# Attention layers: the output quads turned in 32x32 blocks on VectorE instead of on TensorE, and the small work moved between slots

## The chip, the cores and the metric

The kernel runs on one core of one Trainium2 chip. The metric is the device time of one execution in microseconds. Engines are named as in the profile: PE is TensorE (its weight loads are PEld), DVE is VectorE, ACT is ScalarE, POOL is GpSimd, and SP is the sync engine, which issues the DMAs.

## The reference

A token embedding, an attention over source embeddings and a gate come first (called the tower here, untouched by the change). Then come four attention layers on 16 sequences of 512 tokens, width 128, 8 heads, and at the end one more projection and a norm. The four layers are what the change touches:

```python
def layer(xc, p):
    wq, wk, wv, rw, wo, bob, dw, g1, bn1, w1, bb1, w2, bb2 = p
    B, S, D = xc.shape
    H = rw.shape[0]
    F = D // (2 * H)
    qs = (xc @ wq.T).reshape(B, S, H, 2, F)
    ks_ = (xc @ wk.T).reshape(B, S, H, 2, F)
    scores = jnp.einsum('bqhif,bkhif->ibhqk', qs, ks_) * F ** (-0.5)
    atts = jax.nn.softmax(scores, axis=-1)
    att = atts[0] - dw * atts[1]
    vs = (xc @ wv.T).reshape(B, S, H, D // H)
    o = jnp.einsum('bhqk,bkhe->bqhe', att, vs)
    o = o / jnp.sqrt(jnp.mean(o * o, axis=(-2, -1), keepdims=True) + RMS_EPS) * rw
    xa = (o.reshape(B, S, D) @ wo.T + bob) * (1.0 - dw)
    xc = xa + xc
    h = _layernorm(xc, g1, bn1)
    h = jax.nn.gelu(h @ w1.T + bb1, approximate=False)
    xc = h @ w2.T + bb2 + xc
    return (xc, None)
```

Each head has two softmaxes, so there are 16 groups of queries and keys. The mean of squares runs over all 128 numbers of a token.

## The kernel before

An **item** is one sequence in one layer, and there are 64. Item `it` runs 64 **slots** n = 0 to 63 on PE, ACT and DVE. They do three things at once: the attention of item `it`; the score maxima of item `it + 1`; and small work for the rest (the tail of item `it - 1`: output norm, output projection, layer norm, MLP; the end of the MLP of item `it - 2`; the projections of item `it + 2`).

In a slot PE makes one score tile s_ps (`score`, 128 queries x 512 keys of the next item), of which DVE takes the row maximum (`maximum`, L576), and one transposed tile st_ps (`score_t`, L301), of which ACT takes the exponential into `probs` (`exps`, L477). Each kind has three PSUM buffers, so PE can be three tiles ahead at most. The two kinds use different halves of the rows of the array. In the eight slots of `EXTRA` there are two st tiles, so the st tiles end eight slots early, and slots 56 to 63 have an s tile alone. After each four st tiles `weigh_values` (L325) multiplies four groups of `probs` by the values into the one PSUM buffer `o_ps`, 32 columns of the array each. Four such steps fill a **quad** (4 of the 16 groups), so an item has four quads.

The output path of a quad: ACT copies `o_ps` to SBUF (`copy_quad`, which frees `o_ps`), PE turns it with four 128x128 transposes into the one PSUM work buffer (`turn_quad`, L334; slots 36, 39 and 57, and slot 15 of the next item), and DVE divides by the sums of the exponentials (`normalise`, L588 and L593). In the next item POOL combines the two softmaxes and squares (`combine`, L746 to L759), DVE sums the squares (slot 24), POOL takes the root (`root_mean`), PE turns the result (`turn_o`, slot 22), ACT scales it, PE projects it (`project_o`, slot 28), and DVE adds it (`add_attention`, slots 29 and 30), followed by `statistics` (31) and `moments` (32). POOL makes `xn` (`norm_x`), PE turns it (`turn_h`, 41), then come four `up` products (43, 47, 50, 53), a Gelu on ACT at the end of the item with a table load on each side of it, four `down` products in the item after (3, 6, 9, 12), and `add_mlp` on DVE (13). `turn_x` (18) and two `project` (25 and 33) make the q and k of item `it + 2`; POOL splits each into three bf16 parts (`split_projection`), and SP writes these to DRAM six times each (`stage_operand`, L198) and reads them back in four parts (`load_operands`, L209), of which the first is needed at slot 0 of the next item. `move_maxima` carries the maxima over DRAM into the q operands in two halves.

The order on each engine is written out by hand, in these slots. Waits are semaphores, and each engine does its instructions in order.

## Time and profile before

| | before |
|---|---|
| median of 3 runs (lowest to highest) | 4395.19 us (4384.24 to 4400.96) |
| profiled execution | 4392.96 us |
| its span, first to last instruction | 4391.1 us |
| mean granted clock of TensorE | 0.939 of full speed |
| PE busy, share of the span | 92% |
| DVE busy | 79% |
| ACT busy | 76% |
| POOL busy | 43% |

A share of busy time is a mean over the whole span. The tower takes about the first 600 us and the last projection some 150 us at the end; the 64 items lie between. The ends of matmuls are modelled, so two rows of PE can overlap, and what an operation costs PE is read from one start to the next start. A row of the timeline with x3 holds three instructions of a kind in a run.

### The profile page before, as it was taken

The numbers are of one execution on the slowest core, as the hardware profiler recorded it, in microseconds if no ns is written. First come the engines' busy times: TensorE is split into PE (matmuls) and PEld (weight loads), VectorE is DVE, ScalarE is ACT, GpSimd is POOL, SyncE is SP. The second block draws the span as 40 slices with busy tenths as digits, with TensorE's granted clock in tenths as the row PEclk, the third lists the DMA queues.
The fourth block names the chain that finished last, engine by engine and source line by source line (L and its number), as shares of the span: only waits on it lengthen the run. The fifth ranks groups of instructions, "written<-read, shape, count | busy, mean of one in ns | idle before, by whom it ended". The sixth has DMA issues, their size and how long they took to land. (4 is left out here: it accounts for less than half of the span.)

```text
span 4391.1 us, 78360 instructions
## 1 busy us (share of the span) xinstructions
PE 4030.3 (92%) x24466; PEld 1446.0 (33%) x24466; DVE 3454.8 (79%) x7308; ACT 3330.5 (76%) x6052; POOL 1869.5 (43%) x2716
## 2 busy tenths in 40 slices
PE   4888869999999999999999999999999999999944
PEld 2333322333333333333333333333333333333323
DVE  3677748888888888888888888888888888888639
ACT  2667736888888888888888888888888888888744
POOL 7667322434434334343333343344444443344336
PEclk6778958999999999999999999999999999999965
DMA  4323122222322322222223222222222322222112
GB/s 119 94 84 102 59 73 76 92 91 92 91 92 91 92 91 92 91 92 91 92 91 92 91 91 90 91 90 90 90 90 91 91 92 91 92 91 92 54 52 72
DMA packets 393301, 386.63 MB, mean 88 GB/s; under 512 B 109431, under 2 KB 346527, under 8 KB 391175
## 3 DMA queue, kind: packets, MB, share of 16 engines
q1 hardware_dynamic: 386743, 369.03, 27.3%
q0 software_dynamic: 6144, 12.60, 1.1%
q8 instruction: 197, 3.23, 0.3%
q14 instruction: 217, 1.78, 0.1%
HBM read 234.80 MB, written 146.53 MB: 87 GB/s over the span
## 5 line engine op out<-in xcount | busy, mean ns | idle before, releaser
L576 DVE TENSOR_REDUCE mx<-s_ps 128x1 f32<-128x512 f32 x4096 | 2614.3, 683 | 583.9 <-PE s_ps L313 573.7
L477 ACT ACTIVATE probs<-st_ps 128x512 f32<-128x512 f32 x4096 | 2242.4, 604 | 613.8 <-PE st_ps L301 603.1
L313 PE MATMUL s_ps<-k_ops,q_ops 48*128 48x512 bf16 x4096 | 1296.8, 387 | 16.3 <-DMA k_ops<-scr_k 1.5
L301 PE MATMUL st_ps<-q_ops,k_ops 51*128 51x512 bf16 x4096 | 1205.2, 384 | 23.0 <-ACT probs L477 20.4
L325 PE MATMUL o_ps<-probs,v_ops 128*32 128x512 f32 x8192 | 1094.6, 606 | 0.0
L301 PEld LDWEIGHTS st_ps<-q_ops,k_ops 51*128 51x128 bf16 x4096 | 273.2, 94 | 1157.0 <-ACT probs L477 995.4
L716 POOL CAST m_parts<-mxT 128x32 bf16<-128x32 f32 x128 | 26.9, 210 | 1028.8 <-DVE mxT L582 1028.8
L313 PEld LDWEIGHTS s_ps<-k_ops,q_ops 48*128 48x128 bf16 x4096 | 311.3, 93 | 369.8 <-DVE mx L576 306.3
L746 POOL TENSOR_SCALAR o_neg<-o_norm,ndw 128x512 f32<-128x512 f32 x64 | 99.8, 1560 | 579.7 <-DVE o_norm L593 579.7
L385 PE MATMUL work_ps<-hT,wt 128*128 128x512 f32 x512 | 290.1, 649 | 30.4 <-ACT hT L509 27.7
L393 PE MATMUL work_ps<-wt,u 128*128 128x128 f32 x2048 | 299.7, 291 | 4.7 <-ACT u L520 4.7
L393 PEld LDWEIGHTS work_ps<-wt,u 128*128 128x128 f32 x2048 | 251.8, 194 | 127.6 <-issue 120.4
L325 PEld LDWEIGHTS o_ps<-probs,v_ops 128*32 128x32 f32 x8192 | 161.3, 108 | 353.3 <-issue 251.0
L1371 DVE TENSOR_REDUCE t_mx<-t_s_ps 128x2 f32<-128x500 f32 x256 | 171.5, 676 | 90.2 <-PE t_s_ps L1088 86.1
L1530 POOL DMA_INDIRECT taps_in<-in_tap,idx x192 | 192.7, 1004 | 62.1 <-issue 57.0
L785 POOL TENSOR_SCALAR xn<-x,mv,rstd 128x128 f32<-128x128 f32 x256 | 200.7, 796 | 16.8 <-POOL rstd L779 16.8
L1217 ACT ACTIVATE t_probs<-t_st_ps 125x512 f32<-125x512 f32 x256 | 150.4, 595 | 75.4 <-PE t_st_ps L1100 73.9
L515 ACT ACTIVATE u_in<-work_ps,wt 128x512 f32<-128x512 f32 x256 | 175.9, 687 | 8.7 <-PE work_ps L385 8.7
L334 PE MATMUL work_ps<-bl_ident,oT_raw 128*128 128x128 f32 x1024 | 162.6, 281 | 7.1 <-DVE x L631 0.9
L1088 PE MATMUL t_s_ps<-t_k_ops,t_q_ops 96*128 96x250 bf16 x512 | 115.9, 315 | 52.0 <-DVE t_mx L1371 50.8
L482 ACT COPY oT_raw<-o_ps 128x512 f32<-128x512 f32 x256 | 151.9, 593 | 10.4 <-PE o_ps L325 10.4
L357 PE MATMUL work_ps<-xT,wqk 128*128 128x512 f32 x256 | 147.8, 660 | 10.7 <-ACT xT L495 1.5
(201 smaller groups left out, 4465.0 us busy)
## 6 DMA issues: line engine op xcount, KB each, us to landing
scr_q<-parts SPq DMA_DIRECT2D x384, 128.0 KB, 1.8
scr_k<-parts SPq DMA_DIRECT2D x384, 128.0 KB, 1.8
q_ops<-scr_q SPq DMA_DIRECT2D x512, 96.0 KB, 2.3
k_ops<-scr_k SPq DMA_DIRECT2D x512, 96.0 KB, 2.3
wt<-in_w_tail SPq DMA_DIRECT2D x64, 708.0 KB, 4.7
xs<-x_hist SPq DMA_DIRECT2D x64, 256.0 KB, 2.8
xt<-x_hist SPq DMA_DIRECT2D x64, 256.0 KB, 2.8
x_hist<-x SPq DMA_DIRECT2D x64, 256.0 KB, 2.1
```

Of the source, the lines that this page charges most:

```text
L301: mm(st_ps[t % 3][:], k_ops[par][rows, g // 2, kt * P:(kt + 1) * P], q_ops[par][rows, g // 2, :], start=True, stop=True).then_inc(st_ready, 1)
L313: mm(s_ps[t % 3][:], q_ops[par][rows, g // 2, qt * P:(qt + 1) * P], k_ops[par][rows, g // 2, :], start=True, stop=True).then_inc(s_ready, 1)
L325: last = mm(o_ps[32 * j:32 * j + VW, :], v_ops[par][:, kt, (4 * q + j) // 2, :], probs[:, s % 4, j, :], start=kt == 0, stop=kt == 3)
L334: last = tr(work3[:, a, :], oT_raw[:, q % 2, a * P:(a + 1) * P], ident[:])
L385: mm(work_ps[:], w[:, W10 + j * P:W10 + (j + 1) * P], hT[:], start=True, stop=True).then_inc(w1_ready, 1)
L393: last = mm(work3[:, a, :], u[:, j, a * P:(a + 1) * P], w[:, W20 + j * P:W20 + (j + 1) * P], start=j == 0, stop=j == HT - 1)
L477: A(probs[:, s % 4, n % 4, :], st_ps[t % 3][:], ACT.Exp, scale=SCALE).then_inc(exp_done, 1)
L515: A(u_in[:, j, :], work_ps[:], ACT.Identity, bias=w[:, B10 + j:B10 + j + 1]).then_inc(u_in_done, 1)
L576: V.reduce_max(mx[:, f, c:c + 1], s_ps[t % 3][:], AX.X).then_inc(s_taken, 1)
L785: G.tensor_scalar(xn[:, a, :], x1[:, a, :], mv[:, a, 0:1], rstd[:, a:a + 1], ALU.subtract, ALU.mult).then_inc(xn_done, 1)
L1371: V.reduce_max(mx[:].rearrange("p (h a) -> p h a", a=QT)[:, 2 * n:2 * n + 2, tile], s_ps[t % 2][:, 0:2 * S_KEYS].rearrange("p (i t) -> p i ...
L1530: G.indirect_dma_start(taps_in[s % 2][:, k, tile, :], None, taps[k], bass.IndirectOffsetOnAxis(ap=idx[:, s, c:c + 1], axis=0)).then_inc(ga ...
```

## The change

The quads are turned by DVE straight out of `o_ps`, in 32x32 blocks (`turn_quad` is now DVE's, in slots 18, 32, 46 and 60), and their sums inverted one slot later (`invert`). A block of 32 tokens by 32 columns then has tokens on the partitions. The groups are reordered in the weights on the host, so that two quads hold the first and the second softmax of the same heads. POOL multiplies (`combine`, one call for each quad) and adds in this blocked form into `o_pack`, and squares it. DVE turns `o_pack` back by blocks (`turn_back`, slot 3 of the next item), which gives the layout that `turn_o` gave before. DVE sums squares by block (slot 6), PE adds the four heads' parts with four small products with a 0/1 matrix `sel` (`sum_parts`, slot 15), and DVE scales the mean (`mean_squares`, slot 16). ACT's `copy_quad`, PE's `turn_quad` and `turn_o`, and DVE's `normalise` are gone.

The rest moves: `project_o` to slot 17, `add_attention` to 21 and 23, `statistics` to 25 and 27, `moments` to 29, `turn_x` to 26, the first `project` to 29, `turn_h` to 39, the transpose of the maxima from 33 to 36. POOL splits q and k one after the other, behind `norm_x`, two calls of `combine` and the split of the maxima. SP moves the next item's first maxima ahead of staging q and k.

```diff
--- before.py
+++ after.py
...
+SQ = 32
+BLOCKS = TOK // SQ
...
+QUAD_TURNS = (18, 32, 46, 60)
...
+        o_turn = sb("o_turn", [P, 2, BLOCKS, SQ])
+        rz = sb("rz", [P, 2, BLOCKS])
+        o_part = sb("o_part", [P, 2, BLOCKS, E])
+        o_pack = sb("o_pack", [P, BLOCKS, 2, E])
+        o_sq = sb("o_sq", [P, BLOCKS, SQ])
+        o_back = sb("o_back", [P, TOK])
+        partial = sb("partial", [P, BLOCKS])
+        sel = sb("sel", [P, SQ])
...
+                if maxima:
+                    move_maxima(it + 1, 1 - par, 0)
                 if projections:
                     stage_operand(it + 2, par, 0)
                     stage_operand(it + 2, par, 1)
                     load_operands(it + 2, par, 0)
                     load_operands(it + 2, par, 1)
-                if maxima:
-                    move_maxima(it + 1, 1 - par, 0)
-                if projections:
...
-            def turn_quad(it, q, free, value):
-
-                pe.wait_ge(o_copied, it * 4 + q + 1)
+            def sum_parts(itt, free, value):
+
+                pe.wait_ge(sq_done, itt + 1)
+                pe.wait_ge(const_ready, 5)
                 pe.wait_ge(free, count(value))
-                for a in range(QT):
-                    last = tr(work3[:, a, :], oT_raw[:, q % 2, a * P:(a + 1) * P], ident[:])
-                last.then_inc(oq_ready, 1)
+                for r in range(4):
+                    last = mm(work_ps[SQ * r:SQ * r + SQ, 0:QT], sel[:], partial[:].rearrange("p (a r) -> p r a", r=4)[:, r, :],
+                              start=True, stop=True)
+                last.then_inc(su_ready, 1)
...
-            def turn_o(itt, free, value):
...
-                for a in range(QT):
-                    last = tr(work3[:, a, :], o_tok[:, a, :], ident[:])
-                last.then_inc(ot_ready, 1)
...
-                    turn_quad(it - 1, 3, x2_done if tail_end else v_done, it - 1 if tail_end else it + 2)
-                if n == 18 and projections:
-                    turn_x(it + 2, oq_taken if tail else v_done, 4 * it if tail else 2)
-                if n == 22 and tail:
-                    turn_o(it - 1, xt_done if projections else oq_taken, it + 3 if projections else 4 * it)
-                if n == 25 and projections:
-                    project(it + 2, 0, ot_done if tail else xt_done, it if tail else it + 3)
-                if n == 28 and tail:
-                    project_o(it - 1, w, q_out if projections else ot_done, it + 3 if projections else it)
+                    sum_parts(it - 1, x2_done if tail_end else v_done, it - 1 if tail_end else it + 2)
+                if n == 17 and tail:
+                    project_o(it - 1, w, ms_done, it)
+                if n == 26 and projections:
+                    turn_x(it + 2, x1_done if tail else v_done, it if tail else 2)
+                if n == 29 and projections:
+                    project(it + 2, 0, xt_done, it + 3)
                 if n == 33 and projections:
-                    project(it + 2, 1, x1_done if tail else q_out, it if tail else it + 3)
-                if n == 36:
-                    turn_quad(it, 0, k_out if projections else x1_done, it + 3 if projections else it)
-                if n == 39:
-                    turn_quad(it, 1, oq_taken, it * 4 + 1)
-                if n == 41 and tail:
-                    turn_h(it - 1, oq_taken, it * 4 + 2)
+                    project(it + 2, 1, q_out, it + 3)
+                if n == 39 and tail:
+                    turn_h(it - 1, k_out if projections else x1_done, it + 3 if projections else it)
...
-                if n == 57:
-                    turn_quad(it, 2, u_in_done if tail else oq_taken, HT * it if tail else it * 4 + 2)
...
-            def copy_quad(it, q):
-                act.wait_ge(pv_done, it * STEPS + 4 * (q + 1))
-                act.wait_ge(oq_ready, count(it * 4 + q - 1))
-                nc.scalar.copy(oT_raw[:, q % 2, :], o_ps[:]).then_inc(o_copied, 1)
...
+                A(oT[:], o_back[:], ACT.Copy, scale=w[:, RW0:RW0 + 1]).then_inc(ot_done, 1)
...
-                    if m in (19, 35, 51):
-                        copy_quad(it, m // 16 - 1)
                     if m == 0 and maxima and tail:
                         keep_values(it + 1, 1 - par)
-                    if m == 1 and tail:
-                        copy_quad(it - 1, 3)
-                    if m == issued(18) - 1 and projections:
+                    if m == issued(8) - 1 and tail:
+                        scale_o(it - 1, w)
+                    if m == issued(27) - 1 and projections:
                         copy_x(it + 2)
-                    if m == issued(22) - 1 and tail:
-                        scale_o(it - 1, w)
-                    if m == issued(26) - 1 and projections:
+                    if m == issued(30) - 1 and projections:
...
-                    if m == issued(41) - 1 and tail:
+                    if m == issued(40) - 1 and tail:
...
-            def normalise(it, q):
-
-                src = work_ps[:].rearrange("p (a j w) -> p a j w", a=QT, j=4)
-                dve.wait_ge(oq_ready, it * 4 + q + 1)
...
-                dst = o_norm[:].rearrange("p (a q h) i e -> p a q (h i) e", a=QT, q=QUADS)[:, :, q]
-                V.tensor_tensor(dst, src[:, :, :, 0:E], rz[:, q % 2, :, :].unsqueeze(3).to_broadcast([P, QT, 4, E]),
-                                ALU.mult).then_inc(oq_taken, 1)
+            def turn_quad(it, q):
+
+                dve.wait_ge(pv_done, it * STEPS + 4 * (q + 1))
+                dve.wait_ge(mul_done, count(it * 4 + q - 1))
+                V.transpose(o_turn[:, q % 2].rearrange("p b w -> p (b w)"), o_ps[:]).then_inc(o_copied, 1)
+
+            def invert(it, q):
+                dve.wait_ge(o_copied, it * 4 + q + 1)
+                V.reciprocal(rz[:, q % 2, :], o_turn[:, q % 2, :, E]).then_inc(rz_done, 1)
+
+            def turn_back(itt):
+
+                dve.wait_ge(pk_done, 2 * itt + 2)
+                dve.wait_ge(ot_done, itt)
+                V.transpose(o_back[:], o_pack[:].rearrange("p b i e -> p (b i e)")).then_inc(ot_ready, 1)
...
-                V.reduce_sum(sumsq[:], o_sq[:], AX.X).then_inc(sq_done, 1)
+                dve.wait_ge(su_ready, itt)
+                V.reduce_sum(partial[:], o_sq[:], AX.X).then_inc(sq_done, 1)
...
+            def mean_squares(itt):
+                dve.wait_ge(su_ready, itt + 1)
+                dve.wait_ge(pow_done, itt)
+                V.tensor_scalar(sumsq[:], work_ps[:, 0:QT], 1.0 / D, RMS_EPS, ALU.mult, ALU.add).then_inc(ms_done, 1)
...
-                    if n == 15 and tail:
-                        normalise(it - 1, 3)
-                    if n == 24 and tail:
+                    if n == 3 and tail:
+                        turn_back(it - 1)
+                    if n == 6 and tail:
                         sum_squares(it - 1)
+                    if n == 16 and tail:
+                        mean_squares(it - 1)
+                    if n in QUAD_TURNS:
+                        turn_quad(it, QUAD_TURNS.index(n))
+                    if n - 1 in QUAD_TURNS:
+                        invert(it, QUAD_TURNS.index(n - 1))
+                    if n == 21 and tail:
+                        add_attention(it - 1, (0, 1))
+                    if n == 23 and tail:
+                        add_attention(it - 1, (2, 3))
+                    if n == 25 and tail:
+                        statistics(it - 1, (0, 1))
+                    if n == 27 and tail:
+                        statistics(it - 1, (2, 3))
                     if n == 29 and tail:
-                        add_attention(it - 1, (0, 1))
-                    if n == 30 and tail:
-                        add_attention(it - 1, (2, 3))
-                    if n == 31 and tail:
-                        statistics(it - 1)
-                    if n == 32 and tail:
                         moments(it - 1)
-                    if n == 33 and maxima:
+                    if n == 36 and maxima:
                         turn_maxima(it + 1, 0)
-                    if n == 36:
-                        normalise(it, 0)
-                    if n == 39:
-                        normalise(it, 1)
-                    if n == 57:
-                        normalise(it, 2)
-
...
-                G.tensor_scalar(o_neg[:], o_norm[:, :, 1, :], ndw[:], None, ALU.mult).then_inc(neg_done, 1)
...
-                G.tensor_tensor(o_tok[:].rearrange("p a (h e) -> p (a h) e", h=HEADS), o_norm[:, :, 0, :], o_neg[:],
-                                ALU.add).then_inc(o_done, 1)
...
-                G.tensor_tensor(o_sq[:], o_tok[:], o_tok[:], ALU.mult).then_inc(osq_done, 1)
+            def combine(it, q):
+
+                pool.wait_ge(rz_done, it * 4 + q + 1)
+                pool.nop(nofuse=True)
...
+                    G.tensor_scalar(rz[:, 1, :], rz[:, 1, :], ndw[:], None, ALU.mult).then_inc(neg_done, 1)
...
+                G.tensor_tensor(o_part[:, q % 2], o_turn[:, q % 2, :, 0:E], rz[:, q % 2, :].unsqueeze(2).to_broadcast([P, BLOCKS, E]),
+                                ALU.mult).then_inc(mul_done, 1)
...
+                    G.tensor_tensor(o_pack[:, :, q // 2, :], o_part[:, 0], o_part[:, 1], ALU.add).then_inc(pk_done, 1)
+
+            def square(it):
+                pool.wait_ge(pk_done, 2 * it + 2)
...
+                packed = o_pack[:].rearrange("p b i e -> p b (i e)")
+                G.tensor_tensor(o_sq[:], packed, packed, ALU.mult).then_inc(osq_done, 1)
...
-                G.tensor_scalar(rms[:], sumsq[:], 1.0 / D, RMS_EPS, ALU.mult, ALU.add).then_inc(ms_done, 1)
...
-                G.tensor_tensor(rms[:], rms[:], half[:], ALU.pow).then_inc(pow_done, 1)
...
+                G.tensor_tensor(rms[:], sumsq[:], half[:], ALU.pow).then_inc(pow_done, 1)
...
-                    prepare(it - 1, w)
-                    combine(it - 1)
                     root_mean(it - 1)
+                constants(it, wt[par])
+                combine(it, 0)
+                if tail:
+                    norm_x(it - 1)
+                combine(it, 1)
+                if maxima:
+                    split_maxima(it + 1, 0)
                 if projections:
                     split_projection(it + 2, 0)
-                if tail:
-                    norm_x(it - 1)
-                if projections:
                     split_projection(it + 2, 1)
-                if maxima:
-                    split_maxima(it + 1, 0)
+                residual(it)
                 if tail:
                     add_bias(it - 1, w)
+                combine(it, 2)
+                combine(it, 3)
+                square(it)
```

The first table is DVE, from `add_mlp` (slot 13) on, in an item in the middle of the layers. Before:

```order
L631 TENSOR_TENSOR x<-work_ps,x1b 128x512
L576 TENSOR_REDUCE mx<-s_ps 128x1 x2
L588 RECIPROCAL rz<-work_ps 128x16
L593 TENSOR_TENSOR o_norm<-work_ps,rz 128x4x64
L576 TENSOR_REDUCE mx<-s_ps 128x1 x9
L599 TENSOR_REDUCE sumsq<-o_sq 128x4
L576 TENSOR_REDUCE mx<-s_ps 128x1 x5
L609 SCALAR_TENSOR_TENSOR x<-work_ps,rms,xb 128x128 x2
L576 TENSOR_REDUCE mx<-s_ps 128x1
L609 SCALAR_TENSOR_TENSOR x<-work_ps,rms,xb 128x128 x2
L576 TENSOR_REDUCE mx<-s_ps 128x1
L617 BN_STATS stats<-x 128x6 x4
```

After:

```order
L623 TENSOR_TENSOR x<-work_ps,x1b 128x512
L557 TENSOR_REDUCE mx<-s_ps 128x1 x3
L589 TENSOR_SCALAR sumsq<-work_ps 128x4
L557 TENSOR_REDUCE mx<-s_ps 128x1 x2
L569 STREAM_TRANSPOSE o_turn<-o_ps 128x512
L557 TENSOR_REDUCE mx<-s_ps 128x1
L573 RECIPROCAL rz<-o_turn 128x16
L557 TENSOR_REDUCE mx<-s_ps 128x1 x2
L599 SCALAR_TENSOR_TENSOR x<-work_ps,rms,xb 128x128 x2
L557 TENSOR_REDUCE mx<-s_ps 128x1 x2
L599 SCALAR_TENSOR_TENSOR x<-work_ps,rms,xb 128x128 x2
L557 TENSOR_REDUCE mx<-s_ps 128x1 x2
```

The normalisation of the last quad (reciprocal and product) behind slot 15 and the sum of squares behind slot 24 are gone from this stretch. A scale, a turn of a quad with its reciprocal one maximum later, and `add_attention` come here instead, with two maxima between the small pieces.

The second table is POOL, from the constants or the root to `norm_x` and what follows it. Before:

```order
L771 TENSOR_SCALAR rms<-rms,omd 128x4
L698 CAST parts<-qk 128x512
L701 TENSOR_TENSOR rest<-qk,parts 128x512
L704 CAST parts<-rest 128x512
L707 TENSOR_TENSOR parts<-rest,parts 128x512
L776 TENSOR_SCALAR rstd<-mv 128x4
L779 TENSOR_TENSOR rstd<-rstd,half 128x4
L785 TENSOR_SCALAR xn<-x,mv,rstd 128x128 x4
L698 CAST parts<-qk 128x512
```

After:

```order
L735 TENSOR_SCALAR bos<-wt,omd 128x128
L755 TENSOR_TENSOR o_part<-o_turn,rz 128x256
L788 TENSOR_SCALAR rstd<-mv 128x4
L791 TENSOR_TENSOR rstd<-rstd,half 128x4
L797 TENSOR_SCALAR xn<-x,mv,rstd 128x128 x4
L750 TENSOR_SCALAR rz<-rz,ndw 128x16
L755 TENSOR_TENSOR o_part<-o_turn,rz 128x256
L764 TENSOR_TENSOR o_pack<-o_part 128x16x16
L712 CAST m_parts<-mxT 128x32
L715 TENSOR_TENSOR m_rest<-mxT,m_parts 128x32
L718 CAST m_parts<-m_rest 128x32
L721 TENSOR_TENSOR m_parts<-m_rest,m_parts 128x32
```

Before, the split of q (L698 to L707) stands ahead of the layer norm (L776 to L785) and that of k right behind it. Now both follow the last row shown here: behind the layer norm, the second call of `combine` (L750 to L764) and the split of the maxima.

The third table is SP, from the load of the tail weights to the first operand loads. Before:

```order
L240 DMA wt<-in_w_tail 128x1416
L198 DMA scr_q<-parts 128x512 x6
L198 DMA scr_k<-parts 128x512 x6
L209 DMA q_ops<-scr_q 48x2x512 x2
L209 DMA k_ops<-scr_k 48x2x512 x2
L209 DMA q_ops<-scr_q 48x2x512 x2
L209 DMA k_ops<-scr_k 48x2x512 x2
L219 DMA scr_m<-m_parts 32x3x32 x4
```

After:

```order
L245 DMA wt<-in_w_tail 128x1416
L224 DMA scr_m<-m_parts 32x3x32 x4
L230 DMA q_ops<-scr_m 3x4x512 x2
L203 DMA scr_q<-parts 128x512 x6
L203 DMA scr_k<-parts 128x512 x6
L214 DMA q_ops<-scr_q 48x2x512 x2
L214 DMA k_ops<-scr_k 48x2x512 x2
```

The maxima (`scr_m`) moved ahead of the staging of q and k, and the four operand loads of an item now follow each other.

## Rows read from the trace of the kernel before

**Rows 1.** The page: busy time by engine, and granted TensorE clock by slice
```profile
PE 4030.3 (92%) x24466; PEld 1446.0 (33%) x24466; DVE 3454.8 (79%) x7308; ACT 3330.5 (76%) x6052; POOL 1869.5 (43%) x2716
...
PEclk6778958999999999999999999999999999999965
```

**Rows 2.** One item in four stretches: busy us (instructions), clock, DMA share
```profile
core 0: us, PE busy (x) PEld busy (x) DVE busy (x) ACT busy (x) POOL busy (x), PEclk, DMA share, GB/s
2064.90:2089.43 24.53, 23.98 (x162) 7.95 (x161) 22.18 (x49) 20.61 (x40) 15.61 (x19) 1.00 0.25 84
2089.43:2101.67 12.24, 12.24 (x68) 2.80 (x68) 8.55 (x14) 10.29 (x20) 3.32 (x7) 1.00 0.44 132
2101.67:2108.22 6.55, 6.23 (x36) 2.38 (x34) 6.21 (x12) 6.49 (x8) 0.00 (x0) 1.00 0.43 123
2108.22:2120.00 11.78, 11.53 (x84) 5.48 (x84) 8.94 (x16) 8.19 (x17) 3.21 (x8) 1.00 0.16 47
```

**Rows 3.** The tile xt's load, one for each item
```profile
L239 SPq DMA_DIRECT2D xt<-x_hist x64: 331/344/352, 689.6 to 4162.4; - x64
```

**Rows 4.** Timeline of PE in that item: start us, us, operation, idle before
```profile
2082.91 0.63 PE L334 MATMUL work_ps<-bl_ident,oT_raw 128*128 128x128 f32 x4
2083.48 0.39 PE L301 MATMUL st_ps<-q_ops,k_ops 51*128 51x512 bf16 x1
...
2083.70 0.38 PE L301 MATMUL st_ps<-q_ops,k_ops 51*128 51x512 bf16 x1
...
2084.16 1.06 PE L325 MATMUL o_ps<-probs,v_ops 128*32 128x512 f32 x8
2085.16 0.39 PE L301 MATMUL st_ps<-q_ops,k_ops 51*128 51x512 bf16 x1
...
2089.43 1.10 PE L385 MATMUL work_ps<-hT,wt 128*128 128x512 f32 x2 [0.42 <-ACT hT L509]
```

**Rows 5.** Timeline of DVE in the same item
```profile
2077.96 0.60 DVE L609 SCALAR_TENSOR_TENSOR x<-work_ps,rms,xb 128x128 f32<-128x128 f32 x2
2078.48 0.68 DVE L576 TENSOR_REDUCE mx<-s_ps 128x1 f32<-128x512 f32 x1
...
2082.42 0.20 DVE L582 STREAM_TRANSPOSE mxT<-mx 128x32 f32<-128x32 f32 x1
2082.54 1.84 DVE L576 TENSOR_REDUCE mx<-s_ps 128x1 f32<-128x512 f32 x3
2084.30 0.25 DVE L588 RECIPROCAL rz<-work_ps 128x16 f32<-128x16 f32 x1
2084.59 0.42 DVE L593 TENSOR_TENSOR o_norm<-work_ps,rz 128x256 f32<-128x256 f32 x1
2084.93 1.88 DVE L576 TENSOR_REDUCE mx<-s_ps 128x1 f32<-128x512 f32 x3
...
2103.71 5.05 DVE L576 TENSOR_REDUCE mx<-s_ps 128x1 f32<-128x512 f32 x8
```

**Rows 6.** The smallest operation of DVE: ns min/median/max, first and last start
```profile
L670 DVE MEMSET v_ops<- x2: 85/85/85, 629.0 to 629.1; 128x32 f32 x2
```

**Rows 7.** Timeline of POOL in the same item
```profile
2082.09 0.24 POOL L776 TENSOR_SCALAR rstd<-mv 128x4 f32<-128x4 f32 x1 [2.24 <-DVE mv L624]
...
2086.84 0.61 POOL L698 CAST parts<-qk 128x512 bf16<-128x512 f32 x1
...
2090.76 0.21 POOL L716 CAST m_parts<-mxT 128x32 bf16<-128x32 f32 x1
...
2092.05 1.27 POOL L793 TENSOR_TENSOR x1b<-x,wt 128x512 f32<-128x512 f32 x1
```

**Rows 8.** Timeline of the sync engine (SPq), one item earlier
```profile
2035.79 2.77 SPq L198 DMA_DIRECT2D scr_k<-parts  x6
2040.05 0.79 SPq L209 DMA_DIRECT2D q_ops<-scr_q  x2
```

**Rows 9.** The page's DMA issues: KB each, median us to landing
```profile
q_ops<-scr_q SPq DMA_DIRECT2D x512, 96.0 KB, 2.3
```

102 lines of the change are left out of this document (53 added, 49 removed).

## The prediction

> **What bounds the kernel now.** I read the page first. PE is busy 92% of the span, DVE 79%, ACT 76%, POOL 43% [rows 1]. Those shares mix three stages, so I went to the items. The load of xt, one for each item, starts 64 times from 689.6 to 4162.4 us: 3472.8 / 63 = 55.1 us an item [rows 3]. I cut one item of 55.1 us at four points of PE's timeline, its slot 15, slot 43, the s tile of slot 57 and the s tile of slot 3, and asked for the busy times of the stretches [rows 2]. (The last window ends at slot 15 of the next item.)
>
> - Slots 15 to 43: 24.53 us, PE 23.98, DVE 22.18, ACT 20.61.
> - Slots 43 to 57: 12.24 us, PE 12.24, DVE 8.55.
> - Slots 57 to 3: 6.55 us, DVE 6.21, ACT 6.49, PE 6.23. There are only s tiles here until slot 0, and ACT runs its Gelu. PE's 6.23 is not work of 6.23, since matmul ends are modelled. What sets the pace is the run of eight maxima, 5.05 us with no gap [rows 5].
> - Slots 3 to 15: 11.8 us, PE 11.5, DVE 8.94.
>
> So PE bounds three stretches and DVE the third one, and in the first DVE is only 1.8 us behind PE. The granted clock is 1.00 (2.4 GHz) in all four [rows 2].
>
> Prices, all from one start to the next. PE: a turn of a quad costs 2083.48 - 2082.91 = 0.57 us, a pair of st and s tiles 0.22, four products with the values 1.00 [rows 4]. With the gap around such a step I use 1.09 for it, and 0.65 for a turn with its gap. An s tile that waits for DVE also holds everything behind it. DVE: three maxima and what follows them take 2084.30 - 2082.54 = 1.76, thus 0.6 each (5.05 for eight gives 0.62); I use 0.61. A normalisation is 2084.93 - 2084.30 = 0.63. Half of `add_attention` is 0.52, the small transpose 0.12 [rows 5].
>
> **The change, part by part.**
>
> 1. *PE loses five turns* (four quads and `turn_o`) and the wait of 0.42 us for hT ahead of the first up product [rows 4], since `turn_h` comes two slots earlier. Four of the turns lie in slots 15 to 41; the one of slot 57 lies beside DVE's run of maxima and is worth nothing. It gains `sum_parts`: eight passes with 4 columns. Bounds: nothing, and 1.0 us, the eight long passes of the values product [rows 4]. I take 0.4, since 4 columns are far nearer to nothing. PE alone would save 4 x 0.57 + 0.42 - 0.4 = 2.3 us in slots 15 to 43.
>
> 2. *ACT loses four copies.* It bounds no stretch outside the Gelu, so nothing in full items; perhaps 2 us in the last item, which has no maxima.
>
> 3. *DVE loses four normalisations* (2.5 us) *and gains five 128x512 transposes, four reciprocals and a small scale.* The trace has only a 128x32 transpose, 0.20 us [rows 5]. Upwards: DVE's smallest row is 0.085 us [rows 6], so at most 0.115 us for 32 columns, 1.84 for 512, 1.93 in all. Downwards: 0.42, the row of a 256-element operation [rows 5]. I take the 0.68 of a maximum over 512 f32 elements from PSUM, 0.63 from start to start: the 128x32 row with fixed part 0.17 (of the 0.25 for 16 elements of the reciprocal most is fixed) leaves 1 ns a column. For a reciprocal I use 0.2 (0.1 to 0.29), for the scale 0.15.
>
> The row of the small transpose fixes neither end, and a page speaks against my price. The Trainium skill, "VectorE: DVE Perf Modes", section The three transpose paths, has 311 ns for a 128x128 bf16 transpose on DVE. Four of these are an estimated 1.24 us for a quad, near rival A below; by it the gain would be about 0.1 us an item and not 1.8. The 0.20 us of the 128x32 row neither bears it out nor excludes it.
>
> 4. *Slots 15 to 43, walked.* From `sum_parts`: 0.4, two pairs, the values step 1.09, `project_o` 1.16 (the up product's 1.10 [rows 4] and a gap), the pair of slot 18 at 0.22 and its landing 0.1: DVE begins the maximum of slot 18 after 3.4 us. From there DVE has no hole. Slots 18 to 35 are 18 maxima, 11.0; two turns 1.26; two reciprocals 0.4; `add_attention` 1.04; statistics and moments 1.0 (2078.48 to 2082.42 holds four maxima, half of `add_attention` and these [rows 5]); together 14.7. PE's s tile of slot 38 needs the maximum of 35. Then PE again: pairs of 38 to 43 with one extra st tile 1.5, two values steps 2.18, `turn_h` 0.65, and 0.1: 4.4. Sum 3.4 + 14.7 + 4.4 = 22.5 against 24.53, so 2.0 less. The saving of PE is cut, as DVE takes the lead from slot 18 to 35.
>
> In this walk lies the new wait of PE: at slot 20 its values step waits for the turn (o_ps is one buffer). Behind it stand all s and st tiles. DVE ends the maximum and the turn 0.61 + 0.63 after the s tile of slot 18, and PE has only three pairs, 0.66, to do: about 0.7 us. But DVE has s tiles 19 and 20 in PSUM, 1.2 us and a reciprocal, over the step's 1.0, so it does not run dry and the wait is not on the path. At slots 34 and 48 a projection or an up product fills the time.
>
> 5. *Slots 43 to 57:* one turn and reciprocal, DVE 8.55 + 0.8 = 9.4 of 12.24. Hidden; nothing changes.
>
> 6. *Slots 57 to 3:* DVE trades a normalisation (0.63) for a turn and a reciprocal (0.83): 0.2 more, on the path.
>
> 7. *Slots 3 to 15:* `turn_back` 0.63 and the sum of squares 0.6 into DVE's 11.8 - 8.94 = 2.9 us of idle time: hidden. `turn_back` is DVE's new wait, on POOL; the maxima from slot 4 stand behind it and PE behind them. After the reciprocal of slot 61, POOL does a small scale, a product and an add of 256 elements. A 128x512 pass is 1.27 [rows 7]; half of it with a fixed part is 0.7. So 0.3 + 0.7 + 0.7 and gaps of 0.15 make 2.1. DVE does six maxima first, 3.7. Spare: 1.6.
>
> 8. *POOL and SP.* DVE's moments now end 13.6 us after `sum_parts` (3.4 + 12 maxima 7.3, one turn and reciprocal 0.83, 2.1 for the rest). POOL's `norm_x` takes 2086.84 - 2082.09 = 4.75 and 0.1 to start, the second `combine` 2.1, the split of the maxima 1.3, and the splits of q and k 3.92 each [rows 7]: k is split after 29.7. SP takes 4.26 from the first write of k to the first operand load [rows 8], 1.2 until the last of the four loads is issued (0.4 each), and that lands in 2.3 [rows 9]: 37.5. The maxima now go ahead of q, while SP would have waited for POOL. PE wants the operands for slot 0 of the next item at 22.5 + 12.2 + 4.7 = 39.4 (from slot 57 DVE has to take five maxima and a turn, and 6.55 holds 1.0 over its eight maxima and normalisation). Spare: 1.9, and 1.2 more before DVE runs dry. Before, k was split at 2090.76, 17 us ahead of the next slot 0 [rows 7].
>
> Sum: 2.0 - 0.2 = 1.8 us an item, about 61 full items: 110. With 3 us for the last items and the serial tail, 113. The profiled execution took 4392.96 us (median of the runs 4395.19), so 4280.
>
> **The rivals.**
>
> *A, no change: a large transpose costs 1.18, the middle of my two bounds.* That is 0.5 more, twice in DVE's run of slots 18 to 35 and once in 57 to 3, 1.5 in all; the gain falls to 0.3, giving 4393 - 61 x 0.3 = 4375. For it: nothing here measured a large transpose. Against: the 1 ns a column above.
>
> *B, slower: a large transpose costs more still.* Break-even is 1.8 / 3 = 0.6 above my price, an operation of 1.28. At the upper bound of 1.93 it is 3 x 1.25 = 3.75 more, 1.95 lost per item: 4393 + 61 x 1.95 = 4512. For it: the bound itself. Against: the other rows of small operations put the fixed part well above 0.085.
>
> *C, operands late.* If POOL's strided products or SP put the first operands 3.1 us or more later than in step 8, every further microsecond costs 61. At 1 us beyond, 4341. For it: the chain moments, layer norm, splits, SP is serial and crosses three engines. Against: 3.1 us to spare.
>
> *D, PE stays the bound.* If DVE's run has more room than my walk gives, 2.3 to 2.7 us an item are saved: 4393 - 61 x 2.5 = 4240. Against: DVE's 22.18 of 24.53 before.
>
> A change that does not do what it says is excluded by the order of the instructions: the turns are gone from PE.
>
> **How the numbers follow.** My forecast (4240 to 4335) has 0.65, D 0.07, C and mixtures of waits that eat half the gain (4335 to 4371) 0.08, A (4371 to 4415) 0.09, B and anything like it 0.11. For the range: the low bound of the transpose gives 0.26 x 3 x 61 = 48 less, 4232; upwards it takes in C and most of A: 4235 to 4385. The forecast alone: 4240 to 4335. Within 0.5% (22 us) a measurement cannot tell a change. Faster by more: 0.65 + 0.07 + 0.08 = 0.80; within: 0.09; slower: 0.11.
>
> **What would show it.** The period of the load of xt: 53.3 us instead of 55.1. The transposes o_turn <- o_ps: 0.68 us; over 1.1 is A or B. In slots 18 to 35 DVE shows no idle time, and PE's s tiles wait for maxima there; the stretch to the first up product takes 22.5 us. Slots 57 to 3 take 6.75. Waits of PE for q_ops or k_ops at slot 0 would be C; an idle DVE ahead of `turn_back` would be POOL late. The forecast is wrong if DVE idles between slots 18 and 35, as PE would then bound, or if PE's granted clock leaves 1.00 inside an item.

## The result, and the profile of the changed kernel

The changed kernel takes 4351.84 us (median of 5 runs, 4349.43 to 4364.43); the kernel before 4398.02 (5 runs, 4384.24 to 4402.53). The ratio is 0.9904, with a 95% interval from 0.9882 to 0.9926: about 1% faster, which is more than the 0.5% that a measurement can tell. The two profiled executions took 4392.96 and 4350.95 us, 42 less. I had forecast 4280, 113 less.

The page, with the rows that answer to [rows 1]:

```profile
PE 3895.0 (90%) x23698; PEld 1351.3 (31%) x23698; DVE 3521.9 (81%) x7437; ACT 3193.6 (73%) x5796; POOL 1949.7 (45%) x3036
...
PEclk6787958999999999999999999999999999999965
...
L569 DVE STREAM_TRANSPOSE o_turn<-o_ps 128x512 f32<-128x512 f32 x256 | 181.1, 708 | 28.1 <-PE o_ps L329 28.1
```

PE is busy 135 us less, DVE 67 us more. The clock row looks as before, since a slice of 109 us is too coarse for what happens in it: the mean granted clock of the run fell from 0.939 to 0.928. The load of xt, once an item [rows 3], and three of its issues from the timeline of the sync engine:

```profile
L244 SPq DMA_DIRECT2D xt<-x_hist x64: 335/348/351, 686.2 to 4124.5; - x64
...
2104.09 0.35 SPq L244 DMA_DIRECT2D xt<-x_hist  x1
2158.01 0.35 SPq L244 DMA_DIRECT2D xt<-x_hist  x1
2214.65 0.35 SPq L244 DMA_DIRECT2D xt<-x_hist  x1
```

From the first load to the last is 3438.3 us, 34.5 less than before. But the items are of two lengths: 53.92 and then 56.64 us. From the fifth item on, three items of 53.94 are followed by one of 56.65, 15 times in all, while before nearly every item took 55.11. So an item as such became 1.17 us shorter, and every fourth pays 2.7 us back.

An item of 53.94 us cut at the same four places as [rows 2] (stretch, then us and busy us of PE, PEld, DVE, ACT, POOL with counts, granted clock, DMA share, GB/s):

```profile
1995.80:2019.14 23.34, 21.96 (x152) 6.74 (x153) 20.84 (x47) 18.44 (x36) 10.72 (x21) 1.00 0.16 55
2019.14:2031.39 12.25, 12.25 (x70) 2.76 (x68) 9.62 (x16) 10.29 (x21) 9.13 (x10) 1.00 0.42 134
2031.39:2037.91 6.52, 5.50 (x31) 1.86 (x30) 6.32 (x12) 6.46 (x8) 1.14 (x3) 1.00 0.53 158
2037.91:2049.71 11.80, 11.55 (x85) 5.50 (x85) 10.05 (x18) 8.22 (x17) 2.42 (x6) 1.00 0.32 89
```

Only the first stretch moved: 23.34 us instead of 24.53 in [rows 2], where I had forecast 22.5. It is full for nobody now: PE 21.96, DVE 20.84 of 23.34. The others took 12.25, 6.52 and 11.80 against 12.24, 6.55 and 11.78.

Where the first stretch loses its time, in the timelines of PE, DVE and ACT of the next item (start, us, engine and line, operation, idle time before it and what ended it):

```profile
2049.71 0.24 PE L339 MATMUL work_ps<-partial,sel 128*32 128x4 f32 x8
...
2050.65 1.06 PE L329 MATMUL o_ps<-probs,v_ops 128*32 128x512 f32 x8
2051.69 1.13 PE L370 MATMUL work_ps<-wt,oT 128*128 128x128 f32 x8
2052.75 0.39 PE L305 MATMUL st_ps<-q_ops,k_ops 51*128 51x512 bf16 x1
...
2053.83 0.39 PE L305 MATMUL st_ps<-q_ops,k_ops 51*128 51x512 bf16 x1 [0.25 <-ACT probs L467]
...
2054.67 1.07 PE L329 MATMUL o_ps<-probs,v_ops 128*32 128x512 f32 x8 [0.45 <-DVE o_turn L569]
2055.67 0.39 PE L305 MATMUL st_ps<-q_ops,k_ops 51*128 51x512 bf16 x1
```
```profile
2053.21 0.69 DVE L557 TENSOR_REDUCE mx<-s_ps 128x1 f32<-128x512 f32 x1 [1.07 <-PE s_ps L317]
2053.82 0.70 DVE L569 STREAM_TRANSPOSE o_turn<-o_ps 128x512 f32<-128x512 f32 x1
2054.45 0.65 DVE L557 TENSOR_REDUCE mx<-s_ps 128x1 f32<-128x512 f32 x1
2055.02 0.23 DVE L573 RECIPROCAL rz<-o_turn 128x16 f32<-128x16 f32 x1
2055.18 0.63 DVE L557 TENSOR_REDUCE mx<-s_ps 128x1 f32<-128x512 f32 x1
2056.13 0.69 DVE L557 TENSOR_REDUCE mx<-s_ps 128x1 f32<-128x512 f32 x1 [0.32 <-PE s_ps L317]
```
```profile
2053.18 2.06 ACT L467 ACTIVATE probs<-st_ps 128x512 f32<-128x512 f32 x4 [1.56 <-PE st_ps L305]
```

The values step and project_o of slot 17 follow each other, from 2050.65 to 2052.75: 2.1 us in which PE hands out no tile. DVE runs dry for 1.07 us, ACT for 1.56. DVE can therefore turn the quad only from 2053.82, PE waits 0.45 for it at slot 20, and DVE runs dry again, for 0.32 us here (ahead of the maximum of slot 21) and for 0.42 (slot 35), 0.40 and 0.28 further on: 2.5 us of idle time on DVE in slots 15 to 43. The hole of slot 35, in the item before:

```profile
2013.85 1.29 DVE L557 TENSOR_REDUCE mx<-s_ps 128x1 f32<-128x512 f32 x2 [0.42 <-PE s_ps L317]
```

Now the long item. Granted clock and work around the end of its slots 57 to 3, the first three rows; in the last two the same place of an item without the fall:

```profile
2190.00:2199.70 9.70, 8.68 (x48) 2.63 (x46) 8.34 (x16) 8.88 (x12) 1.91 (x5) 1.00 0.51 156
2199.70:2206.40 6.70, 6.70 (x27) 2.92 (x27) 5.03 (x9) 3.23 (x7) 2.43 (x6) 0.50 0.51 147
2206.40:2214.00 7.60, 7.60 (x59) 3.76 (x58) 5.05 (x8) 4.84 (x9) 0.00 (x0) 0.99 0.01 3
2082.00:2091.85 9.85, 8.83 (x53) 2.69 (x49) 8.49 (x16) 9.03 (x13) 2.06 (x5) 1.00 0.59 184
2091.85:2098.50 6.65, 6.40 (x47) 3.67 (x46) 6.11 (x12) 4.56 (x10) 2.42 (x6) 1.00 0.40 108
```

For 6.7 us PE is granted 0.50, which is 1.2 instead of 2.4 GHz. The same eight down products take 2.07 us in the long item and 1.16 in the other, in PE's timeline:

```profile
2092.16 1.16 PE L392 MATMUL work_ps<-wt,u 128*128 128x128 f32 x8
...
2200.25 2.07 PE L392 MATMUL work_ps<-wt,u 128*128 128x128 f32 x8
```

What PE did before the fall: s and st tiles alone, a pair every 0.6 us, paced by DVE's maxima. I call the stretch of such tiles alone up to the first down product the thin run. These rows are from an item without a fall; the tile pairs repeat to the first down product at 2092.16:

```profile
2088.34 0.72 PE L348 MATMUL work_ps<-wv,xT 128*128 128x128 f32 x5
2088.99 0.39 PE L317 MATMUL s_ps<-k_ops,q_ops 48*128 48x512 bf16 x2
...
2090.04 0.37 PE L317 MATMUL s_ps<-k_ops,q_ops 48*128 48x512 bf16 x1 [0.45 <-DVE mx L557]
...
2090.66 0.39 PE L317 MATMUL s_ps<-k_ops,q_ops 48*128 48x512 bf16 x1
2090.88 0.38 PE L305 MATMUL st_ps<-q_ops,k_ops 51*128 51x512 bf16 x1
```

This thin run lasts from 2088.99 to 2092.16, 3.2 us. In the long item the same run begins at 2196.86, the clock falls at 2199.7, and the down product starts at 2200.25: the fall comes inside the thin run, near its end. Before, in the same item as [rows 2], the run lasted 2.7 us, without the wait of 0.45:

```profile
2105.85 0.39 PE L313 MATMUL s_ps<-k_ops,q_ops 48*128 48x512 bf16 x2
...
2106.33 0.37 PE L313 MATMUL s_ps<-k_ops,q_ops 48*128 48x512 bf16 x1
...
2108.53 1.16 PE L393 MATMUL work_ps<-wt,u 128*128 128x128 f32 x8
```

PE also does less in the whole stretch since the turn of slot 57 has left it: busy 5.50 of 6.52 us, against 6.23 of 6.55 in [rows 2]. From 800 to 4100 us the granted clock of the kernel before is 1.00 throughout; in the changed kernel the mean of that stretch is 0.98.

### The profile page after: what moved, and what is told of

Same layout as the page of the kernel before. It is cut to its first block and busy times, and to the rows that moved or that the text cites. A ratio compares the mean times of both kernels' runs of the same rounds, so it can differ in the third digit from the quotient of the medians.

```text
span 4349.2 us, 77721 instructions
## 1 busy us (share of the span) xinstructions
PE 3895.0 (90%) x23698; PEld 1351.3 (31%) x23698; DVE 3521.9 (81%) x7437; ACT 3193.6 (73%) x5796; POOL 1949.7 (45%) x3036
## 5 line engine op out<-in xcount | busy, mean ns | idle before, releaser
L467 ACT ACTIVATE probs<-st_ps 128x512 f32<-128x512 f32 x4096 | 2202.8, 602 | 752.1 <-PE st_ps L305 742.2
L329 PE MATMUL o_ps<-probs,v_ops 128*32 128x512 f32 x8192 | 1106.9, 613 | 30.6 <-DVE o_turn L569 29.0
L780 POOL TENSOR_TENSOR rms<-sumsq,half 128x4 f32<-128x4 f32 x64 | 66.3, 1037 | 723.5 <-DVE sumsq L589 723.5
L392 PE MATMUL work_ps<-wt,u 128*128 128x128 f32 x2048 | 318.7, 303 | 4.9 <-ACT u L506 4.9
L392 PEld LDWEIGHTS work_ps<-wt,u 128*128 128x128 f32 x2048 | 269.4, 206 | 142.5 <-issue 135.1
L750 POOL TENSOR_SCALAR rz<-rz,ndw 128x16 f32<-128x16 f32 x128 | 41.9, 327 | 484.1 <-DVE rz L573 484.1
L569 DVE STREAM_TRANSPOSE o_turn<-o_ps 128x512 f32<-128x512 f32 x256 | 181.1, 708 | 28.1 <-PE o_ps L329 28.1
L788 POOL TENSOR_SCALAR rstd<-mv 128x4 f32<-128x4 f32 x64 | 14.6, 228 | 399.9 <-DVE mv L616 399.8
L755 POOL TENSOR_TENSOR o_part<-o_turn,rz 128x256 f32<-128x256 f32 x256 | 159.0, 621 | 39.6 <-POOL rz L750 27.6
```

Of the source, the lines that this page charges most:

```text
L329: last = mm(o_ps[32 * j:32 * j + VW, :], v_ops[par][:, kt, 4 * (q // 2) + j, :], probs[:, s % 4, j, :], start=kt == 0, stop=kt == 3)
L392: last = mm(work3[:, a, :], u[:, j, a * P:(a + 1) * P], w[:, W20 + j * P:W20 + (j + 1) * P], start=j == 0, stop=j == HT - 1)
L467: A(probs[:, s % 4, n % 4, :], st_ps[t % 3][:], ACT.Exp, scale=SCALE).then_inc(exp_done, 1)
L569: V.transpose(o_turn[:, q % 2].rearrange("p b w -> p (b w)"), o_ps[:]).then_inc(o_copied, 1)
```

## The experiments

Each was timed beside the kernel before on the same chip; the medians of the kernel before were 4387.45 (first four), 4394.10 (next four) and 4393.62 (last two). An item is the time between two loads of xt, and items are counted in the profiled execution. Every edit is to the changed kernel.

**1. Extra work on PE at slot 57.** Four transposes whose result nobody uses, as long as the turn that left.

```diff
+            def keep_busy(it, free, value):
+                pe.wait_ge(free, count(value))
+                for a in range(QT):
+                    tr(work3[:, a, :], ident[:], ident[:])
...
+                if n == 57:
+                    keep_busy(it, u_in_done if tail else k_out, HT * it if tail else it + 3)
```

> The changed kernel with four PE transposes of the identity into the free work buffer at slot 57 of each item (results unused; the output is unchanged). Theory 1, the clock: in 16 of 64 items the period of the load of xt is 56.65 us and not 53.94, because the granted TensorE clock falls to 0.50 for about 6.8 us right behind slots 57 to 3, where PE now has less to do than before the change. With 0.57 us more of PE's work at slot 57, beside DVE's run of maxima, no clock fall is left inside an item, every item takes 53.9, and the time falls by 16 x 2.7 = 43 us to about 4309. Theory 2, late operands: the long items come from DMAs (staging k took 3.8 us of issuing and not 2.8 in some items, and PE waited 0.9 us for k_ops at slot 0). Then the extra work changes nothing: 4352, still every fourth item 56.65.

Measured: 4352.11 us, ratio 0.9908 (0.9884 to 0.9932), the same as the changed kernel. Items of 53.94 and every fourth of 56.65, as without it. Work at the head of slots 57 to 3 does not keep the clock up. The thin run behind it is as it was, 3.2 us; the fall, if it comes from thin work, comes from what lies right ahead of it.

**2. The same work at slot 45**, where PE is full: it must cost its own time.

```diff
+                if n == 45 and tail:
+                    keep_busy(it, u_in_done, HT * (it - 1) + 1)
```

> Control: the same four transposes, but in slot 45, where PE is busy without them (results unused; the output is unchanged). Theory 1: PE's quiet stretch of slots 57 to 3 is as before, so the clock falls remain, about one item in four or another share of them; and the 0.57 us lies on PE's path: 4352 + 61 x 0.6 = 4388 if the number of falls stays. Theory 2 says the same time, so this run tells only where the work has to stand, not whether. If the falls vanish here too, it is the amount of work and not its place.

Measured: 4366.02 us, ratio 0.9946 (0.9927 to 0.9965). Items of 54.65: 0.71 more each, so the stretch 43 to 57 is PE's, as forecast. But the long items are gone, except three, the 13th to the 15th. The work was to be the control of run 1, far from the thin run, and the falls all but vanished, though a thin run here is as long as in the changed kernel. Thin work alone does not decide whether the clock falls; something else, the length of an item perhaps, has a part in it. The profiled execution took 4354.43 us at a mean clock of 0.939 and was the fastest of eight; the others went up to 4375.78 at 0.935, so they have had more falls than the three that are seen.

**3. project_o one slot later.**

```diff
-                if n == 17 and tail:
+                if n == 18 and tail:
```

> The output projection in slot 18 instead of 17, else the changed kernel. In the changed kernel a values step and the projection follow each other in slot 17 (2.1 us in which DVE and ACT get no tile: DVE idles 1.07 us, ACT 1.56), and at slot 20 PE then waits 0.25 us for ACT and 0.46 for the turn of the quad. Theory A, the double step starves DVE and ACT and the turn's latency then holds PE: with the projection between the s tile of slot 18 and the values step of slot 20 the turn is over when PE comes to slot 20; slots 15 to 43 fall from 23.35 by 0.5 to 0.8 us, a period of 53.2 to 53.4, 30 to 45 us less in all if the clock falls stay as many. Theory B, DVE's sum is the bound (20.9 us busy of 23.39): DVE's idle time only moves, less than 0.2 us an item, under 12 us.

Measured: 4283.61 us, ratio 0.9762 (0.9736 to 0.9788), the largest step of the single edits that keep the full output, and more than the 30 to 45 us expected. Slots 15 to 43 of one item, by windows:

```profile
2024.05:2046.57 22.52, 21.84 (x155) 6.74 (x153) 20.96 (x47) 18.59 (x36) 10.73 (x21) 1.00 0.18 58
```

That is 0.82 us less, and PE's and DVE's work is that of the changed kernel to 0.12 us: the double step of slot 17 costs this. The length is the 22.5 us that I had forecast for the kernel as it stood, but by another sum (see step 4 below). Items of 53.09, every third of 54.24: the falls are there still, at 1.15 us instead of 2.7, for each is about half as long, here from 2066.3 to 2069.7:

```profile
2066.30:2069.60 3.30, 3.30 (x16) 1.18 (x18) 3.28 (x6) 2.03 (x5) 1.65 (x5) 0.50 0.49 145
```

Of the 68 us some 54 are the shorter items (63 x 0.85), the rest the shorter falls. DVE now has no hole ahead of the maximum of slot 18; it still has one ahead of that of slot 21, as its timeline shows:

```profile
2025.80 1.34 DVE L557 TENSOR_REDUCE mx<-s_ps 128x1 f32<-128x512 f32 x2
2027.06 0.70 DVE L569 STREAM_TRANSPOSE o_turn<-o_ps 128x512 f32<-128x512 f32 x1
2027.86 0.69 DVE L557 TENSOR_REDUCE mx<-s_ps 128x1 f32<-128x512 f32 x1
...
2029.61 0.69 DVE L557 TENSOR_REDUCE mx<-s_ps 128x1 f32<-128x512 f32 x1 [0.36 <-PE s_ps L317]
```

**4. Short turns.** The turn of a quad takes 32 of its 512 columns; the other 480 are not turned, and the attention output is made of a constant there.

```diff
-                V.transpose(o_turn[:, q % 2].rearrange("p b w -> p (b w)"), o_ps[:]).then_inc(o_copied, 1)
+                V.transpose(o_turn[:, q % 2, 0], o_ps[:, 0:SQ]).then_inc(o_copied, 1)
...
+            V.memset(o_turn[:], 1.0).then_inc(const_ready, 1)
```

> The turn of a quad takes only the first 32 of 512 columns out of o_ps (the rest of o_turn keeps a constant; so the output is not the reference's). It takes about 0.5 us off each of four turns on DVE and off PE's wait at slot 20, and leaves PE's work as it is. Theory B, DVE bounds slots 18 to 35 as my walk had it: two turns there and one in slots 57 to 3 are worth 3 x 0.5 = 1.5 us an item, a period of 52.4, about 4260 with clock falls as many. Theory A, PE and DVE take turns as the bound and DVE idles 2.5 us in slots 15 to 43: there only PE's wait at slot 20 (0.46) and part of the turn at 32 go, so 0.5 to 0.7 there and 0.5 in slots 57 to 3: a period of 52.8 to 53.0, 4285 to 4300.

Measured: 4249.42 us, ratio 0.9681 (0.9652 to 0.9711). Items of 52.95 and no long one. Four turns that are some 0.5 us shorter (0.708 us against the 0.20 of a 128x32 one [rows 5]), 2.0 us of DVE's work, bring 1.0 us an item: in this kernel a turn's time counts at half, where rival A had it at three turns out of four. The total is lower than expected because the falls went too: the granted clock is 1.00 from 800 to 3980 us. The thin run is 2.7 us here, as in the kernel before, and the wait in it is gone:

```profile
2045.95 0.39 PE L317 MATMUL s_ps<-k_ops,q_ops 48*128 48x512 bf16 x2
...
2046.50 0.37 PE L317 MATMUL s_ps<-k_ops,q_ops 48*128 48x512 bf16 x1
```

The down product starts at 2048.64. So it is DVE's turn of slot 60, which lies among these maxima, that made the thin run longer. That the falls went with it fits theory 1 of the clock; but the length of the item changed too, so this run alone does not show it.

**5. Extra work inside the thin run.** Two transposes in each of slots 1 and 2, into the free o_ps.

```diff
+            def keep_busy(it):
+                pe.wait_ge(o_copied, it * 4)
+                for a in range(2):
+                    tr(o_ps[:, a * P:(a + 1) * P], ident[:], ident[:])
...
+                if n in (1, 2) and tail:
+                    keep_busy(it)
```

> The changed kernel with two PE transposes of the identity in slot 1 and two in slot 2 of each item, into o_ps, which is free there (results unused; the output is unchanged). Extra work at slot 57 left the 56.65 us items as they were, and at slot 45 it took them away at the price of 0.7 us an item. Theory 1, the quiet part that matters is PE's thin work of slots 62 to 2 (s and st tiles alone, 0.22 us of work in each 0.6, for 3.1 us now and 2.7 before the change): filled, the granted clock stays at 1.00 in every item, each takes 53.9 to 54.1 us, and the time falls by up to 43 us to 4309 to 4320. Theory 3, the falls depend on the length of the item alone (which point of it a look of the chip falls on), not on how thin PE's work is there: the items keep 53.94 and every fourth one 56.65, 4352. Theory 2, late operands: also 4352.

Measured: 4336.37 us, ratio 0.9865 (0.9848 to 0.9882), 15 us faster than the changed kernel though it does more. Items of 54.13, and 9 long ones of 55.3, scattered: fewer falls, and 1.2 us each instead of 2.7, for 0.19 us more in every item. Theory 1 expected none.

**6. The projection of the values at slot 63 instead of 61**, so that 1.16 us of real work cut the thin run: s and st tiles alone for 2.0 us ahead of the down product.

```diff
-                if n == 61 and projections:
+                if n == 63 and projections:
```

> The values of the item after next are made in slot 63 instead of 61 (1.1 us of PE's work inside the thin part), nothing added. Theory 1: the thin part is cut in two and the clock falls go, with items of 53.9 to 54.1: 4309 to 4320. Theory 3: 4352. If ACT gets the values late (it copies them between its first two exponentials behind the Gelu), the item grows by 0.1 to 0.5 us, 6 to 30 us in all.

Measured: 4327.65 us, ratio 0.9855 (0.9832 to 0.9877). In the profiled execution, of 4314.87, items of 53.94 as before and about one in six of 54.6. The undisturbed item is the same to 0.01 us; only the long items changed, from 15 at 2.7 to 10 at 0.65. That execution was the fastest of five; the slowest took 4345.61 at a mean clock of 0.924 instead of 0.936, so the number of falls varies.

The falls that are left have moved. None comes behind the 2.0 us ahead of the down product. They begin 2.7 us earlier in the item, at the projection of the values, behind s tiles alone with one values step among them, here from 2336.55 on; the projection then takes 1.97 us instead of 1.16:

```profile
2338.04 1.06 PE L329 MATMUL o_ps<-probs,v_ops 128*32 128x512 f32 x8
2339.04 0.86 PE L317 MATMUL s_ps<-k_ops,q_ops 48*128 48x512 bf16 x3
2340.21 0.39 PE L317 MATMUL s_ps<-k_ops,q_ops 48*128 48x512 bf16 x1 [0.31 <-DVE mx L557]
```
```profile
2340.70:2344.00 3.30, 3.30 (x16) 1.99 (x16) 2.84 (x7) 2.12 (x3) 1.67 (x3) 0.50 0.74 207
```

The last row is a window with the granted clock at 0.50. So the move took the falls away where it shortened the thin run, and they came where it left more thin work together.

**7. The sync engine loads operands first.** The move of the next maxima goes back behind the first two operand loads.

```diff
-                if maxima:
-                    move_maxima(it + 1, 1 - par, 0)
                 if projections:
...
                     load_operands(it + 2, par, 1)
+                if maxima:
+                    move_maxima(it + 1, 1 - par, 0)
+                if projections:
                     load_operands(it + 2, par, 2)
```

> SP's order of before (stage q and k, load the first two operand parts, then the maxima), else the changed kernel. The maxima's rows of q_ops are needed at slot 0. In the trace of the changed kernel the operand loads of the first two parts end at 2035.5 in an item whose slot 0 is at 2035.3; the maxima would be read in 4.3 us later, 2040, and land at 2041.5 or so. The first exponential can start at 2036.5. If the move is needed: about 5 us later per item at the first st tile, 61 x 5 = 300, a time of 4600 to 4680. If it is only order: 4352.

Measured: 4661.06 us, ratio 1.0599 (1.0577 to 1.0621). The waits of PE from 600 to 4000 us (what waited, for what: us in total, times, longest):

```profile
PE st_ps L306 <- DMA q_ops<-scr_m: 289.7, 55, 7.3
```

5.3 us in each of the 55 items of this stretch. Over the whole run it is 325 us in 62 items, about the 309 us by which the kernel is slower than the changed one. The order on the sync engine is part of the change; with the rest alone the kernel is 6% slower than the one before. This run falls in the expected range.

**8. Runs 3 and 5 together.**

> The projection in slot 18, which gave items of 53.09 us and every third of 54.25, with the four transposes of slots 1 and 2. Theory 1: every item takes 53.1, the time falls by 20 x 1.16 = 23 us from 4284 to about 4261. Theory 3: 4284, still every third item longer; or another share, if the extra work changes the length of an item.

Measured: 4272.62 us, ratio 0.9731 (0.9710 to 0.9751). Items of 53.28 with 10 of 54.43. Theory 1 expected no fall and 4261.

**9. The projection of the values at slot 58**: the same instructions as the changed kernel, in an order that makes the thin run longer, 4.8 us.

```diff
+                if n == 58 and projections:
+                    values(it + 2, u_in_done if tail else k_out, HT * it if tail else it + 3)
...
-                if n == 61 and projections:
-                    values(it + 2, u_in_done if tail else k_out, HT * it if tail else it + 3)
```

> The values in slot 58 instead of 61, else the changed kernel: the same work, but PE's thin part (s and st tiles alone) now runs from slot 60 to 2 instead of from 62 to 2. Theory 1: more items have a clock fall than the 16 of the changed kernel, or longer ones; the other items still take 53.9 us, as DVE sets the pace there: 4370 to 4430. Theory 3 (only the length of the item counts): 53.94 and every fourth 56.65, 4352.

Measured: 4456.88 us, ratio 1.0159 (1.0136 to 1.0182): slower than the kernel before, and than I expected. Items alternate between 55.56 and 57.08 us. They are 1.6 and 3.1 us longer than 53.94, where a short fall cost 1.15 (run 3) and a long one 2.7; so an estimated 0.4 us of each is the order itself and not the clock. Windows over two of them show a fall in each:

```profile
2078.00:2084.00 6.00, 5.97 (x30) 2.21 (x28) 5.92 (x12) 4.20 (x9) 3.48 (x8) 0.72 0.71 211
...
2134.00:2142.00 8.00, 8.00 (x31) 3.26 (x31) 6.12 (x11) 3.85 (x8) 3.24 (x7) 0.57 0.40 106
```

In PE's timeline the thin run goes from 2130.84 to the down product at 2135.63, and DVE's maxima release its tiles:

```profile
2130.84 0.60 PE L317 MATMUL s_ps<-k_ops,q_ops 48*128 48x512 bf16 x3
2132.01 0.39 PE L317 MATMUL s_ps<-k_ops,q_ops 48*128 48x512 bf16 x1 [0.57 <-DVE mx L557]
...
2133.30 0.37 PE L317 MATMUL s_ps<-k_ops,q_ops 48*128 48x512 bf16 x1 [0.68 <-DVE mx L557]
```

**10. Runs 3 and 6 together.**

> Both moves of useful work, nothing added: the projection in slot 18 and the values in slot 63. Each alone gave 53.09 us items (with every third at 54.25) and 53.94 us items (with 8 falls of 0.65 us). If they add up: items of 53.1 with falls of at most 0.7 us, 4260 to 4275, the fastest of the kernels without added work.

Measured: 4266.35 us, ratio 0.9716 (0.9694 to 0.9737), the fastest version with the full output and no added work: 2.8% under the kernel before, two slot numbers away from the changed one. Items of 53.09 with 11 of about 53.8.

## Why the prediction was right or wrong

The sign was right and the time inside the range of 4235 to 4385, but not in the 4240 to 4335 that carried 0.65; the size was 2.7 times too large, 113 us against 42. The gap is 71 us. From the items: 63 x (1.8 - 1.17) = 40 for the undisturbed item, 15 x 2.7 = 41 for the long ones, less about 5, since the head (first load 3.4 us earlier) and the end (4.1) of the run brought 7.5 where I had 3. That makes 76, within 5 us of the gap; the uneven first and last items are in that rest. Two steps failed: step 4, and the clock, which the prediction held at 1.00. Both were among its own signs of being wrong. That the time still fell inside the range is luck, for it reached up to 4385 to take in rivals C and A, and neither came about.

By the steps:

- **Step 1**, PE: `sum_parts` takes 0.24 us, 0.17 to the next start, where I took 0.4. The gain on PE of 2.3 us was, if anything, low: without the 0.42 of idle time in it, it is 1.9, and PE's busy time fell by 2.0 in slots 15 to 43. That the turn of slot 57 "is worth nothing" held for PE's time; whether its leaving helped the clock down, run 1 says no: putting the same work back there changed nothing.
- **Step 2**, ACT: its busy time fell by 137 us and no stretch shows it, as forecast.
- **Step 3**, the prices, on which the range hung: the large transpose takes 0.708 us on average and 0.63 from start to start, priced at 0.68 and 0.63. The reciprocal takes 0.23 and 0.16 to the next start, the small scale 0.15 and 0.07, priced at 0.2 and 0.15. So rivals A (1.18) and B (1.93) fall. The estimate of 1.24 us for four 128x128 bf16 transposes, from the Trainium skill, "VectorE: DVE Perf Modes", section The three transpose paths, is not what this operation costs: one 128x512 f32 transpose from PSUM takes 0.708. The one nanosecond a column that I drew from the 128x32 row [rows 5] was the better guide.
- **Step 4**, slots 15 to 43, failed, at "From there DVE has no hole". I put 22.5 us and 2.0 saved; it took 23.34, 1.2 saved. The start was right: I gave DVE the maximum of slot 18 at 3.4 us after `sum_parts`, and it began at 2053.21 - 2049.71 = 3.50. The 1.07 us in which the double step of slot 17 leaves DVE without a tile are inside these 3.4. From there to the end of the maximum of slot 35 it took 15.2 where I had 14.7. DVE's work in it was 0.3 less than priced, but there are the holes of 0.32 and 0.42 us. The last part, PE's, took 4.7 for 4.4. The hole of slot 21 shows what was mis-sized. I had two maxima and a reciprocal as cover over the 1.0 us of the values step. They are 1.36 us, from 2054.45, where the turn hands over to the first of them, to 2055.81. But the values step starts only at 2054.67, 0.22 after the turn, and from the start of the next s tile to the maximum that takes it pass 2056.13 - 2055.67 = 0.46 us, where I counted 0.1. So 0.22 + 1.00 + 0.46 = 1.68 us had to be covered, and 0.32 were not. Run 3 does not take these holes away: 0.36 and 0.42 us are left there. It takes away the 1.07 ahead of slot 18, which the forecast contained. DVE begins that maximum about 2.4 us after `sum_parts`, and 2.4 + 15.4 + 4.7 comes to 22.5. That this equals the forecast is luck: two errors of about the same size, one in each direction.
- **Steps 5 and 6**: 12.25 us, unchanged as forecast (and run 2 shows that PE is the bound there); then 6.52 against 6.75 forecast and 6.55 before. The 0.2 more for DVE did not appear as length. But these slots are where the clock falls, see below.
- **Step 7**: 11.80, hidden as forecast. POOL's last combine took from 2036.30 to 2038.44, 2.1 as worked out, and DVE's `turn_back` began at 2039.66 without a wait, 1.2 us later (1.6 forecast).
- **Step 8**: sized too kindly, and without a price. k is split 30.1 us after `sum_parts` (29.7 forecast), but the loads start at 2031.83, 36.0 after it, where I had 34.0: the sync engine needs more for the staging (the six writes of k took 3.78 us to issue, against 2.77 in [rows 8]). The operands are there at about 40.3 instead of 37.5, when the first weight load is released, later than the 39.4 at which I had PE want it. PE's weight loads wait for it:

```profile
PEld s_ps L317 <- DMA k_ops<-scr_k: 29.4, 30, 1.9
```

In half of the items, and 1 us each. DVE has no gap there (the maxima of 2036.04 follow one another for 2.42 us), and run 3 has the same wait, 29.0 us, with items 0.85 us shorter. So rival C was near but took nothing that I can show.

- **The clock** was as large a miss. The prediction held it at 1.00 in all four stretches, from [rows 2], and named a clock that leaves 1.00 inside an item as what would make it wrong. That happened in every fourth item, at 2.7 us. Late operands are not the reason: 30 items have the wait for k_ops, and only 5 of the 15 long ones are among them. What the runs show is where the falls come, behind thin work of PE. In the changed kernel and runs 1, 3 and 5 the fall comes near the end of the thin run or just behind it. In run 6, which cut that run to 2.0 us and put more s tiles alone together ahead of the projection, the fall went there. With 4.8 us (run 9) there is a fall in every item. With 2.7 us there is none, in the kernel before and in run 4, which has the changed kernel's order and only shorter turns. The run became longer in the changed kernel, 3.2 us against 2.7, because DVE's turn of slot 60 and its reciprocal now lie in that row of maxima, which PE's tiles follow; run 4 undid it. Whether the length of the run counts or the one wait of 0.45 us that came with it, no run separates.

  What is not settled is which items fall. The 15 falls begin at the same place of their items, 41.7 us behind the load of xt (within 0.3), and the items between them do the same work. So the work of an item alone does not decide it, which points to the time at which the work is done. Run 2 fits this, with the same thin run, another length of the items and few falls in the profiled execution; but no edit varied the time alone, and why it is every fourth item at 53.94 us and every third at 53.09 is open. The Trainium skill, "TensorE: Matmul & The Clock Gate", section A second HAM failure mode: psum-queue depth-cycling, tells of a kernel in which short idle times of PE between groups of matmuls made the clock go back and forth between its two levels. That fits: the pairs of tiles here are 0.6 us apart, where a pair costs 0.22 when nothing holds it [rows 4], no wait of PE in the long item's slots 57 to 3 is longer than 0.55 us, and the clock fell to 0.50 and came back each time.

Rival D, PE as the bound with 4240, was not reached either; the best version by order alone is 4266.

## What to carry to other kernels

When work moves from the engine that leads to the one that follows, walk the stretch from its first hole on: two long steps in a row on the leading engine starve both followers, and one slot's difference in where they stand was worth 68 us here, some 54 of it in the items without a fall. Where a step waits for a buffer with one copy, count as uncovered time the step, the release ahead of it (0.22 us here) and the time from the next tile's start to its first use (0.46), not the step alone. After any change that thins TensorE's work, look at the granted clock item by item and not in the slices of a page: a mean of 0.928 instead of 0.939 hid some 40 us, and the order of one 1.16 us projection moved the whole kernel between 4328 and 4457 us.

## What the runs showed of the hardware that I had not expected

- The granted clock fell to 0.50 for 6.7 us near the end of 3.2 us of thin work, with TensorE idle for at most 0.55 us at a time in the item read, and each such fall cost 2.7 us; with 2.7 us of such work in the kernel before it was 1.00 from 800 to 4100 us.
- The falls come regularly in most of the runs: every fourth item of 53.94 us, every third of 53.09, each of 55.56 or 57.08 (run 9), three in all of 54.65 (run 2), none of 52.95 (run 4).
- How many falls there are differs from one execution to the next: run 6 took from 4314.87 us at a mean clock of 0.936 to 4345.61 at 0.924.
- A transpose of 128x512 f32 on DVE costs about what a maximum over as many elements costs, 0.708 and 0.678 us on average, and the one from SBUF 0.704.
- From the start of an s tile on PE to the start of the maximum that waits for it pass 0.46 us.
